# First prelude of a two-mixture kernel: another order of statistics, z buffers, shared work and slot-list arithmetic

**Profile.** One profiled execution on the slowest core, in us unless ns is written; L12 is line 12 of the kernel. 1 busy time (PEld: TensorE's weight loads), 2 busy tenths in 40 slices (PEclk: granted clock), 3 DMA queues, 4 the chain that ended last, 5 costly groups with the idle time before them and its releaser, 6 DMA issues. The chain is left out here.

```text
span 1971.9 us, 30589 instructions; the slowest of 8 cores (1919.2 to 1971.9 us)
## 1 busy us (share of the span) xinstructions
PE 1648.6 (84%) x10299; PEld 824.7 (42%) x10299; DVE 648.9 (33%) x1282; ACT 749.8 (38%) x1564; POOL 570.3 (29%) x596
## 2 busy tenths in 40 slices
PE   1687997999899953678999998778999999787887
PEld 0333443444344422344555554433344444343443
DVE  4173221222121224445555334365412121121221
ACT  2512332233223312256677677511233333232332
POOL 2102320232122213244443334001034345244332
PEclk9897999999999985898999998889999999898999
DMA  9996999999999989359997789995998879679763
GB/s 243 214 144 120 205 209 239 181 209 210 240 179 213 202 199 219 118 106 148 150 147 116 99 103 182 151 149 76 228 288 191 226 167 207 176 136 220 161 125 51
DMA packets 104254, 342.51 MB, mean 174 GB/s; under 512 B 21466, under 2 KB 21722, under 8 KB 99988
## 3 DMA queue, kind: packets, MB, share of 16 engines
q0 software_dynamic: 70176, 215.88, 66.9%
q1 hardware_dynamic: 31716, 115.74, 18.8%
q10 hardware_dynamic: 2192, 8.65, 1.4%
HBM read 411.11 MB, written 142.34 MB: 281 GB/s over the span
## 5 line engine op out<-in xcount | busy, mean ns | idle before, releaser
L579 PE MATMUL bk<-m,m 128*128 128x512 bf16 (+1 forms) x2112 | 439.1, 367 | 33.1 <-ACT m L733 17.3
L597 PE MATMUL bk<-m,m 128*128 128x512 bf16 x1888 | 437.2, 385 | 23.7 <-DVE m L1067 22.8
L579 PEld LDWEIGHTS bk<-m,m 128*128 128x128 bf16 x2112 | 196.7, 98 | 264.5 <-issue 49.1
L1160 POOL DMA_INDIRECT m<-zd,m x135 | 142.1, 1053 | 487.3 <-issue 217.5
L597 PEld LDWEIGHTS bk<-m,m 128*128 128x128 bf16 x1888 | 181.6, 99 | 229.5 <-issue 41.8
L733 ACT ACTIVATE m<-bk,m 128x512 bf16<-128x512 f32 (+1 forms) x264 | 172.0, 658 | 249.3 <-PE bk L579 243.9
L1070 DVE TENSOR_SCALAR m<-bk,m 128x512 f32<-128x512 f32 x150 | 109.4, 749 | 424.9 <-PE bk L597 416.7
L805 ACT COPY m<-bk 128x1024 bf16<-128x1024 bf16 x135 | 136.1, 1010 | 139.4 <-PE bk L707 133.6
L1067 DVE COPY m<-bk 128x512 f32<-128x512 f32 x120 | 83.0, 692 | 286.7 <-DMA Yd<-m 210.3
L353 POOL DMA_DIRECT2D m<-eW x152 | 84.6, 577 | 308.6 <-PE bk L579 161.2
L1803 POOL TENSOR_TENSOR m<-m,m 128x768 bf16<-128x768 bf16 x64 | 106.4, 1663 | 208.6 <-DVE m L1780 208.6
(11 more groups left out here) (162 smaller groups left out, 1533.2 us busy)
## 6 DMA issues: line engine op xcount, KB each, us to landing
m<-eW POOLq DMA_DIRECT2D x136, 512.0 KB
m<-wb SPq DMA_DIRECT2D x30, 2048.0 KB, 14.4
wb<-eW POOLq DMA_DIRECT2D x72, 512.0 KB, 10.3
Yd<-m SPq DMA_DIRECT2D x120, 256.0 KB
wb<-eW POOLq DMA_DIRECT2D x6, 2048.0 KB, 47.3
m<-x ACTq DMA_DIRECT2D x4, 2048.0 KB, 22.5
zd<-m SPq DMA_DIRECT2D x32, 256.0 KB, 14.6
out<-m SPq DMA_DIRECT2D x16, 512.0 KB
```

What stands on the lines that cost most here:

```text
L579: mm = pe.matmul(bank[2 + n % 2][:, 0:w], wt[:, c, dh * P:(dh + 1) * P], XT[:, c, 0:w] if subs[i][2] == 4 else XT5[:, c, :], start=(c == 0 ...
L597: mm = pe.matmul(ybank[q % 3], H[:, c, b * P:b * P + P], wt[:, c, 512 * n:512 * n + 512], start=(c == 0), stop=(c == DC - 1))
L1160: g.indirect_dma_start(xrow[h], None, zd, bass.IndirectOffsetOnAxis(ap=idx[:, b0 + b:b0 + b + 1], axis=0), bounds_check=last_row, oob_is_e ...
```

**Old kernel.**

| | us |
|---|---|
| median of 3 runs | 1966.8 |
| the profiled execution | 1973.55 |
| its span on the slowest core (core 1) | 1971.9 |
| spans of the 8 cores | 1919.2 to 1971.9 |
| PE busy | 1648.6 (84%) |
| ACT busy | 749.8 (38%) |
| DVE busy | 648.9 (33%) |
| POOL busy | 570.3 (29%) |
| mean granted TensorE clock, core 1 | 0.939 of full speed |

**Task.**

```python
def _L0_ffn_ref(x, router_W, router_b, sW1, sb1, sW2, sb2, eW1, eb1, eW2, eb2):
    shared = jax.nn.relu(xt @ sW1 + sb1) @ sW2 + sb2
    logits = xt @ router_W + router_b
    probs = jax.nn.softmax(logits / T, axis=-1)
    top_p, top_i = jax.lax.top_k(probs, K)                 # K = 3 of E = 15
    cw = jnp.zeros((n, E)).at[jnp.arange(n)[:, None], top_i].set(top_p)
    h = jax.nn.relu(jnp.einsum('nd,edh->neh', xt, eW1) + eb1)
    ye = jnp.einsum('neh,ehd->ned', h, eW2) + eb2
    return shared + jnp.einsum('ned,ne->nd', ye, cw)

x = x + 0.5 * ffn(layernorm(x))                            # D = H = 1024
x = x + attention(layernorm(x))                            # 16 heads, window 64
x = x + 0.5 * ffn(layernorm(x))
```

**Change tried.** In the first layer the statistics go in groups of chunks 0, 1 to 3, 4 to 7 and so on, with loads of x cut alike; there are twelve z buffers (the four, four in `Ys` and four in `XT`); the loads of the identity, the router's weights and ScalarE's constants have semaphores of their own, and the other constants are loaded or waited for later; a square root is run early on ScalarE; pieces of the shared network start with chunk 12, and two stand after each router step instead of one; the bf16 copies of the shared weights are stored after all z stores. In both mixtures two of the four operations that make the one-hots go from VectorE to ScalarE.

```diff
@@ sequence and buffers
+            zx = [XT[:, 2 * q:2 * q + 2, :].rearrange("p a b -> p (a b)") for q in range(4)]
-            zb = xb if load_x else xb + [XB5, XT5.rearrange("p c t -> p (c t)")] + zy
+            zb = xb + zy + zx if load_x else xb + [XB5, XT5.rearrange("p c t -> p (c t)")] + zy
+            SG = [[0], [1, 2, 3]] + groups[1:] if load_x else groups
...
             seq.append(("st", 0))
             seq.append(("z", 0))
+            if load_x:
+                seq.append(("st", 1))
             for j in range(nch):
                 if load_x and j % 4 == 2 and j // 4 + 1 < ng:
-                    seq.append(("st", j // 4 + 1))
+                    seq.append(("st", j // 4 + 2))
...
                 seq.append(("t", j))
-                piece(j - 1)
+                if not load_x or j >= 12:
+                    piece(j - 1)
                 if j >= 1:
                     seq.append(("lg", j - 1))
             seq.append(("lg", nch - 1))
+            each = 2 if load_x else 1
             for r in range(NRA):
                 seq.append(("ra", r))
+                for _ in range(each):
+                    piece(nch)
+            seq.append(("pos", 0))
+            for _ in range(each):
                 piece(nch)
-            seq.append(("pos", 0))
-            piece(nch)
             for r in range(NRB):
                 seq.append(("rb", r))
-                piece(nch)
+                for _ in range(each):
+                    piece(nch)
@@ TensorE: its first transpose, its first logits
                         if j == 0 and load_x:
-                            pe.wait_ge(*ld.at("end"))
+                            pe.wait_ge(*ldi.at("cb"))
...
+                        if j == 0 and load_x:
+                            pe.wait_ge(*ldr.at("rW"))
@@ ScalarE
-                    for g in range(4):
-                        s.dma_start(R[:, 4 * g:4 * g + 4, :],
-                                    x[512 * g:512 * g + 512, :].rearrange("(j p) d -> p j d", p=P)
+                    for g in range(5):
+                        a, b = SG[g][0], SG[g][-1] + 1
+                        s.dma_start(R[:, a:b, :], x[P * a:P * b, :].rearrange("(j p) d -> p j d", p=P)
                                     ).then_inc(*xs[g].up("x", 16))
...
+                    s.wait_ge(*warm.at("set"))
+                    s.activation(nmx[0], nmx[0], AF.Sqrt)
...
+                    elif k == "ivd":
+                        j = it[1]
+                        s.wait_ge(*eqr.at((ps, j)))
+                        s.activation(Bb[j % 2][:, :, 0, :], Eb[j % 2], AF.Identity, scale=pix)
+                        s.activation(Bb[j % 2][:, :, 1, :], Eb[j % 2], AF.Identity, scale=float(16 - j)
+                                     ).then_inc(*abr.up((ps, j)))
@@ VectorE: ivd (the splitting of bv and bo moves from the start to the second statistics group)
-                        v.tensor_tensor(out=B[:, :, 0, :],
-                                        in0=iota128[:, 0:NBX].unsqueeze(1).broadcast_to((P, TOPK, NBX)),
+                        v.tensor_tensor(out=E, in0=iota128[:, 0:NBX].unsqueeze(1).broadcast_to((P, TOPK, NBX)),
...
                         v.drain()
-                        v.tensor_scalar_mul(B[:, :, 1, :], B[:, :, 0, :], float(16 - j))
-                        v.drain()
-                        v.tensor_scalar_mul(B[:, :, 0, :], B[:, :, 0, :], pix)
-                        v.drain()
-                        v.nop().then_inc(*abr.up((ps, j)))
+                        v.nop().then_inc(*eqr.up((ps, j)))
@@ SyncE
-                    if load_x and j in (9, 13):
-                        keep_shared(sy, 1 + (j > 9))
+                if load_x:
+                    keep_shared(sy, 1)
+                    keep_shared(sy, 2)
@@ GpSimd
-                    g.dma_start(cb, cbt).then_inc(*ld.up("cb", 16))
-                    g.dma_start(rWb, rW.rearrange("(c p) e -> p c e", p=P)).then_inc(*ld.up("rW", 16))
-                    g.dma_start(maskb, masks).then_inc(*ld.up("mask", 16))
...
+                    g.dma_start(cb, cbt).then_inc(*ldi.up("cb", 16))
+                    g.dma_start(rWb, rW.rearrange("(c p) e -> p c e", p=P)).then_inc(*ldr.up("rW", 16))
                 for n, (tag, W) in enumerate(first_w):
                     if load_x:
-                        g.wait_ge(*xs[(0, 2, 4, 4)[n]].at("x"))
+                        g.wait_ge(*xs[(0, 3, 5, 5)[n]].at("x"))
                     issue_w(g, tag, W, rows=1 if load_x else 2)
+                    if load_x and n == 1:
+                        g.dma_start(maskb, masks).then_inc(*ld.up("mask", 16))
```

More of the change, by code:

```diff
@@ L216, in emit @@
         Bb = [rm.take([P, TOPK, 2, NBX], BF16) for _ in range(2)]
+        Eb = [rm.take([P, TOPK, NBX], BF16) for _ in range(2)]
         e3 = rm.take([P, TOPK, 17], F32)
@@ L234, in emit @@
         ld = sig("const_loaded")
+        ldi = sig("identity_loaded")
+        ldr = sig("router_loaded")
         ldh = sig("const_loaded_sp")
+        ldc = sig("columns_loaded")
+        warm = sig("table_input_ready")
         ld2 = sig("bias_rows_loaded")
         cs = sig("const_split")
-        xs = [sig(f"x_loaded{i}") for i in range(5)]
+        xs = [sig(f"x_loaded{i}") for i in range(6)]
         wl = [sig(f"w_loaded{i}") for i in range(6)]
@@ L246, in emit @@
         zr = sig("z_ready")
-        zst = [sig(f"z_stored{i}") for i in range(10)]
+        zst = [sig(f"z_stored{i}") for i in range(12)]
         tdn = sig("transposed")
@@ L256, in emit @@
         posr = sig("pos_read")
+        eqr = sig("slot_onehots_equal")
         abr = sig("slot_onehots_ready")
@@ L366, in ffn @@
             zy = [t.rearrange("p (a b) -> p a b", a=2)[:, a].bitcast(BF16) for t in Ys for a in range(2)]
-            zb = xb if load_x else xb + [XB5, XT5.rearrange("p c t -> p (c t)")] + zy
+            zx = [XT[:, 2 * q:2 * q + 2, :].rearrange("p a b -> p (a b)") for q in range(4)]
+            zb = xb + zy + zx if load_x else xb + [XB5, XT5.rearrange("p c t -> p (c t)")] + zy
+            nzx = 4 if load_x else 6
+            SG = [[0], [1, 2, 3]] + groups[1:] if load_x else groups
+            sgi = {j: g for g, js in enumerate(SG) for j in js}
             zw, zdt = (D, BF16) if load_x else (D // 2, F32)
@@ L559, in st_chunks @@
                 if load_x:
-                    return groups[g][0], groups[g][-1] + 1
+                    return SG[g][0], SG[g][-1] + 1
                 return (0, 12) if g == 0 else (12, 16)
@@ L717, in pe_prog @@
                         j = it[1]
+                        if j == 0 and load_x:
+                            pe.wait_ge(*ld.at("end"))
+                            pe.wait_ge(*ld2.at("end"))
                         pe.wait_ge(*turned(tseq[it]))
@@ L739, in act_prog @@
                 if load_x:
-                    for g in range(4):
-                        s.dma_start(R[:, 4 * g:4 * g + 4, :],
-                                    x[512 * g:512 * g + 512, :].rearrange("(j p) d -> p j d", p=P)
+                    for g in range(5):
+                        a, b = SG[g][0], SG[g][-1] + 1
+                        s.dma_start(R[:, a:b, :], x[P * a:P * b, :].rearrange("(j p) d -> p j d", p=P)
                                     ).then_inc(*xs[g].up("x", 16))
-                    s.dma_start(R[0:2 * HALO, 16, :], x[TOWN:TX, :]).then_inc(*xs[4].up("x", 16))
+                    s.dma_start(R[0:2 * HALO, 16, :], x[TOWN:TX, :]).then_inc(*xs[5].up("x", 16))
+                    s.wait_ge(*warm.at("set"))
+                    s.activation(nmx[0], nmx[0], AF.Sqrt)
                 for it in seq:
@@ L749, in act_prog @@
                         if g == 0 and load_x:
-                            s.wait_ge(*ldh.at("end"))
+                            s.wait_ge(*ldc.at("cf"))
                         a, b = st_chunks(g)
@@ L757, in act_prog @@
                         j = it[1]
-                        s.wait_ge(*nrr.at((ps, j // 4)))
+                        s.wait_ge(*nrr.at((ps, sgi[j])))
+                        if load_x and j == 4:
+                            s.wait_ge(*ldh.at("end"))
+                            s.wait_ge(*ld2.at("end"))
                         if j >= nz:
@@ L818, in dve_prog @@
                 if load_x:
[L819 to L823, removed]
-                    v.drain()
-                    v.tensor_tensor(out=src, in0=src, in1=hi, op=ALU.subtract)
-                    v.drain()
[L827 to L833, removed]
+                    v.memset(nmx[0], 1.0).then_inc(*warm.up("set"))
                 if not load_x:
@@ L842, in dve_prog @@
                         g = it[1]
+                        if load_x and g == 1:
+                            v.wait_ge(*ldh.at("end"))
+                            v.tensor_scalar_mul(bqc, bqc, 0.125)
+                            hi, md, lo = (XT[0:2, 2 * q:2 * q + 2, :].rearrange("p a b -> p (a b)") for q in range(3))
+                            src = Ys[1][0:2, :]
```

(38 more changed lines are left out.)

**Effect.** Change in run time: -0.71%.

The changed kernel takes 1950.07 us (median of 20 runs); the kernel before took 1971.83 us over its 20 runs. The ratio is 0.9929, 95% interval 0.9903 to 0.9954, so the change gives 14 us (0.0071 x 1971.83). Both medians contain executions in which one die ran at a lower clock; the ratio leaves them out.

What follows compares the result with a forecast made beforehand. The first 169 us were taken to bound the gain: the list 28 us sooner, but gathers held by conversions to near 151 us, saving 18 us. 1966.8 - 18 = 1949, last layer 0 to 2 us; forecast 1948 us, range 1932 to 1964.

Steps and rivals of the forecast that it cites:

- The start is on the path that sets the end, and the gain stays: First 169 us, before the first layer's expert matmuls: experts then keep TensorE full, so the 18 us saved should stay.
- The feared rival: First layer's experts, DMA already full (1.03): 18 us return as waits plus some 15 us more, about 1980 us.
- The list near 135 us: First layer's slot list: could be ready near 135 us instead of 162.71 us, 28 us sooner.
- the start of the shared work: First layer: TensorE waits for the shared network's weights until 57.10 us, where the sum for the list begins.
- 72.5 us of matmuls: TensorE from 57.10 us to the list: shared chains 60.5 us, small group 6 us, slot-list matmuls 6 us.
- 5 us of stalls: TensorE between 57.10 us and the first layer's slot list: estimated waiting of 5 us.
- The gathers land near 151 us: First layer's gathers on GpSimd's DMA queue, behind two conversions landing about 150 us: near 151 instead of 169 us.
- Twelve buffers remove the z-buffer waits: First layer's start: twelve z buffers for four end TensorE's waits for transposes whose buffers are being stored; no separate size.
- Half of the one-hot work to ScalarE: Slot-list arithmetic: half goes on ScalarE, helping the first layer's list come sooner; no separate size there.
- 0 to 2 us: Last layer: the same list arithmetic is hidden behind shared work, so its gain is 0 to 2 us.

Runs made afterwards that it cites:

- the early router: The changed kernel with the last chunk's z buffer placed where only the one-hots will lie, so the router's first step skips its store; 1948.72 us, ratio 0.9944.

**Why the prediction was right, and where its steps missed.**

The time was forecast at 1948 us, 18 us less than 1966.8; measured were 1950.07 us and a gain of 14 us. **The main cause of the measured gain is that the slot list is ready 11.4 us earlier (151.4 instead of 162.8 us, median of the cores) and with it the experts' first block 10.6 us earlier (158.2 instead of 168.8 us). In TensorE's account on core 7 (list at 151.3 instead of 163.9 us) 7.9 us of it are less work in the stretch, mostly work done earlier, the transposes and logits of eight more chunks (13 instead of 5) while TensorE waits for the shared network's weights; 2.7 us are less idling behind them, and 2.0 us an earlier first shared chain.** The gain was there to the end of the experts: their last matmul of the first layer comes 16.8 us earlier. Which part of the change brings the list forward is not settled: three parts undone one at a time moved it by at most 3.6 us, and the earlier statistics (first transpose at 20.1 instead of 32.6 us) were not undone.

Point by point:

- *The start is on the path that sets the end, and the gain stays.* Right. Two kernels had both conversions moved away from the gathers; the one whose list was ready 10 us earlier, at 142.1 instead of 152.1 us, passed its last expert matmul 8.2 us earlier, and its median time was 1960.04 instead of 1965.86 us. The feared rival, experts that take the gain back in DMA waits, did not come: the stretch from first block to last expert matmul is 541.6 us instead of 547.8. Of these 6.2 us, 4.7 lie in TensorE's waits for VectorE's copies of expert rows, which themselves wait for stores of earlier rows: 14.9 instead of 19.6 us in the median core. Why they are shorter isn't settled, and the trace is of one execution: on two of the eight cores the stretch got longer, by 7 and 8 us.
- *The list near 135 us.* This step failed: it was ready at 151.4 us. The sum was the start of the shared work, 72.5 us of matmuls and 5 us of stalls. The matmuls were sized well (72.1 us busy on core 7). The term mis-sized is "5 us of stalls": in the changed kernel TensorE stands for 23.6 us between its first shared chain and the list. Of these, 13.3 us are a wait that the change itself brings: the router overwrites z buffers, one of which holds the last chunk, whose store lands 17 us after its issue; ScalarE waits for the router before a ReLU, and TensorE for that ReLU. With that store out of the router's way the list was ready at 141.8 us. Another 7.9 us are list matmuls that wait for one-hots, now from ScalarE.
- *The gathers land near 151 us, limited by the two conversions ahead in GpSimd's queue.* The mechanism shows in the runs, but in the changed kernel it hardly acts: the first gather is issued at 154.4 us and used 3.8 us later. The list limits it, not the queue. Once the list came at 141.8 us, the conversions did: the first block came at 161.8 us, and with them moved elsewhere at 149.0 us. Their landing was sized too early, about 150 us, by a misreading: 94.1 us is the median of two landings, and the gathers wait for the later one. Core 1 of the kernel before, the line of its conversions (L316), issued at 56.1 and 56.8 us:

```profile
DMA to landing us min/median/max: 86.9/94.1/101.3
```

So it landed at 158 us there already, at 156.2 us in the median core of the changed kernel, and at 162 us on core 3 when the gathers were already queued behind.
- *Twelve buffers remove the z-buffer waits.* The waits went, and it was worth nothing here: with four buffers and all else changed the kernel took 1942.47 us, ratio 0.9904 (0.9868 to 0.9941), with the list at 147.8 us. The logits then come 11 us later, but the router has no store to wait for. The prediction counted the wait that went and not the one that the new place of the buffers brought.
- *Half of the one-hot work to ScalarE.* Small: with it back on VectorE the list came 2.4 us later, and the ratio was 0.9959 (0.9936 to 0.9983). In the last layer 0 to 2 us were forecast; from the first transpose to the list it takes 101.2 instead of 102.5 us, and 101.9 with the work back on VectorE.
- *The order of the shared work.* With the old order restored alone, TensorE stood 15.4 us for the weights again and the logits came 20 us later, but the list only 1.8 us later; ratio 0.996 (0.9921 to 0.9999). The parts stand in for each other: none of the three undone alone (the one-hots, the buffers, the order) cost the list more than 2.4 of its 11.4 us.

The list came 16 us later than estimated, but the forecast had not let it count before 151 us, so the first block missed by 7 us only: it gained 10.6 us where 18 were forecast. The 6.2 us in the experts, which were not forecast, brought the total close. That is luck: had the list come at 135 us, the gathers would most likely still have waited for the conversions until 158 to 160 us, as they did in the two kernels whose lists came at 141.8 and 147.8 us. Between the last expert matmul and the last layer's first transpose the changed kernel takes 4.0 us more than the one before (535.1 and 531.1), but the kernels with one part undone, whose attention is the same, lie between 529.2 and 534.7, so that is no effect to explain.

**What to carry to other kernels.**

When buffers are added in memory that a later stage will overwrite, add the landing of their last store to that stage's start: seventeen microseconds of store were a dearer wait than those between chunks. Take the landing time at the pace that the change will bring, and where several transfers stand ahead, take the last landing and not the median. In a list that sets one order for all engines, one late operand travels through each engine in turn; follow the wait to the engine that started it before sizing stalls. Before a list, an index or a pointer is brought forward, look at what its first user queues behind, since a bulk transfer issued 90 us earlier in the same queue can swallow the whole gain, and is itself not free to move.

**What the runs showed that I had not expected.**

- The conversions land later when gathers are queued behind them: on core 3 at most 99.9 us after issue in the changed kernel, 106.9 us with the list 7.5 us earlier on that core, from issues at the same time (near 55 us). With four z buffers (list at 147.8 us) the later one lands at 158.4 us in the median core, between the 156.2 us of the changed kernel and the 160.4 us with the early router. On core 3 the DMA share falls to 0.67 in 145 to 150 us and 0.38 in 150 to 155 us in the changed kernel, and stays at 0.98 to 1.00 with the gathers queued. I have no run that explains it.
- Moving two conversions, as eight quarters, from the first prelude into attention costs about 19 us (ratio 1.0027 against 0.9929), although the last expert matmul of the first layer comes 5.6 us earlier without them. Attention's conversions then take a median of 13.4 to 15.8 us to land on the eight cores, instead of 9.9 to 11.5 us.
- A 256 KB z store takes 10.8 to 20.2 us to land in the changed kernel (core 7, DMA share 1.04 to 1.10 in 20 to 80 us), with medians of 15.2 to 18.4 us on the eight cores. With four z buffers the medians are 9.3 to 11.3 us, and with twelve buffers and the old order of the shared work 8.8 to 10.6 us. In both the chunks follow each other more slowly (last logits at 81.1 and 90.1 instead of 70.0 us). So four z buffers are enough, and the long landing goes with the rush of chunks that twelve buffers and the new order allow.
